# Attention and FP4 FFN on eight cores: rows normalised during the folding, weights loaded by GpSimd's queue, new last steps, even and odd folding

**Trace summary.** One profiled execution on the slowest core, in us unless ns is written; L12 is line 12 of the kernel. 1 busy time (PEld: TensorE's weight loads), 2 busy tenths in 40 slices (PEclk: granted clock), 3 DMA queues, 4 the chain that ended last, 5 costly groups with the idle time before them and its releaser, 6 DMA issues.

```text
span 3022.4 us, 44157 instructions; the slowest of 8 cores (3008.0 to 3022.4 us)
## 1 busy us (share of the span) xinstructions
PE 2873.5 (95%) x13688; PEld 1341.1 (44%) x13688; DVE 2582.3 (85%) x3778; ACT 990.0 (33%) x1059; POOL 643.0 (21%) x778
## 2 busy tenths in 40 slices
PE   7679999999999995999999999999999999999998
PEld 2234444444444442444444444444444444444443
DVE  4479999999999975888888889888888988888885
ACT  3167666666666661111111111111111111111110
POOL 0256555555545540000000000000000000000000
PEclk9889999999999997999999999999999999999999
DMA  8468767667777746232232232332332332322321
GB/s 242 102 154 177 173 157 157 152 149 159 155 168 169 168 107 218 68 78 71 69 78 65 75 78 63 77 72 68 77 70 71 75 71 72 75 71 69 78 64 44
DMA packets 566057, 325.38 MB, mean 108 GB/s; under 512 B 519104, under 2 KB 519104, under 8 KB 564800
## 3 DMA queue, kind: packets, MB, share of 16 engines
q1 hardware_dynamic: 546240, 253.34, 39.9%
q0 software_dynamic: 18432, 67.12, 5.5%
q10 hardware_dynamic: 1152, 2.10, 0.2%
HBM read 127.96 MB, written 78.64 MB: 68 GB/s over the span
## 4 chain that ended last, share of the span: by engine, by line
PE 71%; DVE 7%; issue 7%; ACT 5%; POOL 4%; DMA 4%; SPq 1%; DVEq 0%; ACTq 0%; POOLq 0%
PE psd L463 20%; PE psa L444 20%; PE psa L447 20%; PE psa L871 8%; PE psa L907 2%; POOL uu L615 2%; ACT uu L690 1%; DMA xqT<-xq 1%; DVE qbm L221 1%; DVE w L792 1%; POOL q L628 1%; DMA qraw<-wu 1%; ACT uu L697 1%; ACT uu L699 1%; ACT uu L701 1%
## 5 line engine op out<-in xcount | busy, mean ns | idle before, releaser
L444 PE MATMUL psa<-wgT,xqT 128*128 128x512 f16 (+1 forms) x3072 | 1090.2, 363 | 20.4 <-DMA xqT<-xq 17.1
L447 PE MATMUL psa<-wuT_sb,xqT 128*128 128x512 f16 (+1 forms) x3072 | 1086.3, 363 | 0.0
L338 ACT ACTIVATE sil<-psa 128x512 f32<-128x512 f32 (+1 forms) x384 | 215.1, 561 | 1422.8 <-PE psa L447 1415.6
L463 PE MATMUL psd<-wdT_sb,hqT 128*128 128x512 f16 x2816 | 619.9, 380 | 4.8 <-DMA hqT<-hq 4.8
L444 PEld LDWEIGHTS psa<-wgT,xqT 128*128 128x128 f16 x3072 | 301.4, 98 | 339.0 <-issue 27.1
L447 PEld LDWEIGHTS psa<-wuT_sb,xqT 128*128 128x128 f16 x3072 | 301.5, 98 | 317.1 <-issue 4.8
L463 PEld LDWEIGHTS psd<-wdT_sb,hqT 128*128 128x128 f16 x2816 | 275.9, 98 | 325.1 <-issue 7.5
L311 POOL DMA_DIRECT2D out<-xr x64 | 40.1, 626 | 1236.8 <-DVE xr L400 1216.2
L379 DVE TENSOR_TENSOR hf<-sil,psa 128x512 f32<-128x512 f32 (+1 forms) x384 | 245.2, 639 | 40.0 <-ACT sil L338 39.8
L871 PE MATMUL psa<-g_k,xlnT 128*128 128x512 f16 x1024 | 235.4, 384 | 41.7 <-DMA xlnT<-xln 40.3
L229 DVE TENSOR_TENSOR hn<-hf,hiv 128x1024 f16<-128x1024 f32 (+1 forms) x192 | 218.2, 1137 | 20.7 <-DVE hiv L227 0.9
(11 more groups left out here) (81 smaller groups left out, 3137.3 us busy)
## 6 DMA issues: line engine op xcount, KB each, us to landing
x<-x SPq DMA_DIRECT2D x64, 512.0 KB, 5.9
x2spill<-x POOLq DMA_DIRECT2D x64, 512.0 KB, 6.6
xr<-x2spill SPq DMA_DIRECT2D x64, 512.0 KB, 3.5
out<-xr POOLq DMA_DIRECT2D x64, 512.0 KB, 3.2
qraw<-wu SPq DMA_DIRECT2D x22, 512.0 KB, 5.5
qraw<-wg SPq DMA_DIRECT2D x22, 512.0 KB, 4.9
qraw<-wd SPq DMA_DIRECT2D x16, 512.0 KB, 5.2
wuT<-qT SPq DMA_DIRECT2D x22, 256.0 KB, 2.8
```

The costliest lines, as they stand in the source:

```text
L338: s.activation(sil[n % 3][:, 0:w], PSF(n)[:, 0:w], ACT.Silu).then_inc(s_sil, 1)
L444: pe.matmul(PSF(n)[:, 0:w], xqT[r][:, kk, :], WgT[:, kk * DFF + o: kk * DFF + o + w], start=(kk == 0), stop=(kk == 7))
L447: mm = pe.matmul(PSF(n)[:, 512:512 + w], xqT[r][:, kk, :], WuT[:, 8 * o + kk * w: 8 * o + (kk + 1) * w], start=(kk == 0), stop=(kk == 7))
L463: mm = pe.matmul(PSD[:, hh * 512:(hh + 1) * 512], hqT[r][:, gk, :], WdT[:, gk * D + hh * 512: gk * D + (hh + 1) * 512], start=(gk == 0), s ...
```

**Timings so far.**

| what | value |
|---|---|
| time, median of 3 runs | 3096.43 us (3036.65 to 3111.75) |
| the profiled execution: its time / its span | 3023.98 us / 3022.4 us |
| busy share: PE, DVE, ACT, POOL | 95%, 85%, 33%, 21% |
| `x<-x` load of 512 KB by SP, issue to landing | 5.9 us |
| `x2spill<-x` store of 512 KB by GpSimd, issue to landing | 6.6 us |

**Task.**

```python
def _layernorm(x, axis=-1, eps=1e-5):
    m = jnp.mean(x, axis=axis, keepdims=True)
    v = jnp.var(x, axis=axis, keepdims=True)
    return (x - m) / jnp.sqrt(v + eps)

def attn(x, Wq, Wk, Wv):                      # x (32, 2048, 1024), W (1024, 1024)
    q, k, v = (jnp.einsum('bsd,ed->bse', x, W) for W in (Wq, Wk, Wv))
    fk = jnp.fft.rfft(k, axis=-1); fk = fk / (jnp.abs(fk) + 1e-8)
    fq = jnp.fft.rfft(q, axis=-1); fq = fq / (jnp.abs(fq) + 1e-8)
    fkv = jnp.cumsum(fk * jnp.fft.rfft(v, axis=-1), axis=-2)
    return x + jnp.fft.irfft(fkv * jnp.conj(fq), n=1024, axis=-1)

def fp4_linear(x, w):                         # blocks of 16, scale = max / 6, E2M1 grid
    return jnp.einsum('bsk,nk->bsn', fp4_quant_dequant(x), fp4_quant_dequant(w))

def ffn(x, w_gate, w_up, w_down):             # (2816, 1024), (2816, 1024), (1024, 2816)
    h = jax.nn.silu(fp4_linear(x, w_gate)) * fp4_linear(x, w_up)
    return fp4_linear(h, w_down)

x = x + attn(_layernorm(x), Wq, Wk, Wv)
x = x + ffn(_layernorm(x), w_gate, w_up, w_down)
```

**Change tried.** Tiles 0 and 1 are normalised and transposed while the folding runs; six jobs instead of eight stand ahead of the loop, and its first two steps take two jobs each. F is even or odd about row 512, so W's rows c and 1024-c (the host hands the lower half in reversed order) are added and subtracted on VectorE, and the folding multiplies sums with cosines and differences with sines; row 512 is a product of its own. The up and down weights are loaded by GpSimd's queue instead of SyncE's. The last steps of attention and the first of the FFN are put in a new order.

```diff
-    NPRE = 8
+    NPRE = 6
+    NEX = 2
     def jobs_of(i):
...
-        return [NPRE + i] if NPRE + i < NW else []
+        js = [NPRE + 2 * i, NPRE + 2 * i + 1] if i < NEX else [NPRE + NEX + i]
+        return [j for j in js if j < NW]
-    PRO = max(NT - 2, NW - NPRE + 2)
-    NI = max(NT + 3, PRO + 3)
+    PRO = NT - 3
# sync
         qload(0)
         qload(1)
         xlT(0)
+        xlT(1)
         for j in range(NPRE):
+            qload(j + 2)
             qtrans(j)
             qstore(j)
-            qload(j + 2)
...
+            if i == PRO + 2:
+                xqtr(sp, 0)
+            if 1 <= i and i + 1 < NT:
+                xlT(i + 1)
...
-            if i == PRO + 2:
+            if i == NT:
                 sp.wait_ge(s_v, NT)
                 xrload(sp, 1)
                 xrload(sp, 2)
-                wu_load(sp)
-                xqtr(sp, 0)
# gpsimd
-        for j in jobs_of(-1)[:2]:
+        stats_xa(0)
+        stats_xa(1)
+        for j in jobs_of(-1):
             wq_scale(j)
-        stats_xa(0)
-        for j in jobs_of(-1)[2:]:
-            wq_scale(j)
-        for i in range(NI):
+        for i in range(NT + 2):
+            if i == NT:
+                g.wait_ge(s_v, NT)
+                wu_load(g)
...
         stats2(g, 1)
+        xstore(g, NT - 1)
+        g.wait_ge(s_inv, NT)
+        for i in range(NXA):
+            g.wait_ge(s_st[i], 16 * len(range(i, NT, NXA)))
+        wd_load(g)
# scalar
-        for n in range(16):
-            evac_g(n)
-        normx(0)
-        for n in range(16, 24):
+        for n in range(24):
             evac_g(n)
+            if n == 11:
+                normx(0)
+            if n == 15:
+                normx(1)
# vector
-            v.tensor_copy(W16[:, ec * D:(ec + 1) * D], wraw[i % 3][:]).then_inc(s_w16, 1)
+            v.tensor_tensor(We[ki % 2][:, c * D:(c + 1) * D], wf[i % 3][:], rev[:],
+                            ALU.add).then_inc(s_we, 1)
+            v.tensor_tensor(Wo[ki % 2][:, c * D:(c + 1) * D], wf[i % 3][:], rev[:],
+                            ALU.subtract).then_inc(s_wo, 1)
...
-        for i in range(16, 24):
-            wcast(i)
+        for i in range(8, 12):
+            if i == 8:
+                lnstat(0)
+            if i == 11:
+                lnstat(1)
+            wfold(i)
...
             for j in js[:1]:
                 wq_b(j)
+            for j in js[1:]:
+                wq_a(j)
+                wq_b(j)
# tensor: the folding of one block
-                for ec in range(8):
-                    for hh in range(2):
-                        mm = pe.matmul(PSA[n % 3][:, hh * 512:(hh + 1) * 512], ...)
+                for c in range(4):
+                    pe.matmul(ps[:, 0:512], even, F16b[:, c * D: c * D + 512], ...)
+                    pe.matmul(ps[:, 512:513], even, F16b[:, c * D + 512: c * D + 513], ...)
+                    pe.matmul(ps[:, 513:1024], odd, F16b[:, c * D + 513: (c + 1) * D], ...)
+                last = w5[ki][0:1, dc * 128:(dc + 1) * 128]
+                pe.matmul(ps[:, 0:512], last, F16b[0:1, 4 * D: 4 * D + 512], ...)
+                mm = pe.matmul(ps[:, 512:513], last, F16b[0:1, 4 * D + 512: 4 * D + 513], ...)
# tensor: the last steps
-        for i in range(NT + 2):
+        for i in range(NT):
...
+        gu(pe, 0, 0)
+        pe.wait_ge(s_eq, NT)
+        inverse(NT - 2)
+        cum(NT - 1)
+        gu(pe, 0, 1)
+        gu(pe, 0, 2)
+        inverse(NT - 1)
         ffn_tensor(pe)
# vector: the first tile of the FFN
         xstats(v, 1)
-        for t in range(NT):
+        hmul(0, 0)
+        hmul(0, 1)
+        xquant_a(v, 1)
+        hmul(0, 2)
+        x2(v, NT - 1)
+        xquant_b(v, 1)
+        hmul(0, 3)
+        hquant_a(0, 0)
...
+        for t in range(1, NT):
```

More of the change, by code:

```diff
@@ L105, in build @@
         F16b = S1("f16b", [128, 8 * D], F16)
-        W16a = S1("w16a", [128, 8 * D], F16)
-        wraw = [S1(f"wraw_{i}", [128, D]) for i in range(3)]
+        wf = [S1(f"wf_{i}", [128, D]) for i in range(3)]
+        wr0 = S1("wr0", [128, D])
+        wr = [S1(f"wr_{i}", [128, D]) for i in range(2)]
+        w5raw = S1("w5raw", [1, D])
     WgT = SB("wgT", [128, 8 * DFF], F16)
@@ L117, in build @@
         fkq = [SA(f"fkq_{r}", [128, 2, D], F16) for r in range(2)]
+        with contextlib.ExitStack() as scopeQ:
+            SQ_ = lambda n, s, d=F32: scopeQ.enter_context(nc.sbuf_tensor(n, s, d))
+            angb = [SQ_(f"angb_{r}", [128, D]) for r in range(2)]
+            mfs = [SQ_(f"mfs_{r}", [128, D], I16) for r in range(4)]
         qraw = [SA(f"qraw_{i}", [128, D]) for i in range(2)]
@@ L123, in build @@
             SP_ = lambda n, s, d=F32: scopeP.enter_context(nc.sbuf_tensor(n, s, d))
-            W16b = SP_("w16b", [128, 8 * D], F16)
-            angb = [SP_(f"angb_{r}", [128, D]) for r in range(2)]
-            mfs = [SP_(f"mfs_{r}", [128, D], I16) for r in range(4)]
+            We = [SP_(f"we_{r}", [128, 4 * D], F16) for r in range(2)]
+            Wo = [SP_(f"wo_{r}", [128, 4 * D], F16) for r in range(2)]
+            w5 = [SP_(f"w5_{r}", [1, D], F16) for r in range(3)]
         fv = [SA(f"fv_{r}", [128, D], F16) for r in range(2)]
@@ L172, in jobs_of @@
             return list(range(NPRE))
-        return [NPRE + i] if NPRE + i < NW else []
-    PRO = max(NT - 2, NW - NPRE + 2)
-    NI = max(NT + 3, PRO + 3)
+        js = [NPRE + 2 * i, NPRE + 2 * i + 1] if i < NEX else [NPRE + NEX + i]
+        return [j for j in js if j < NW]
+    PRO = NT - 3
+    assert NW - NPRE - NEX <= PRO - 1
     s_const, s_u, s_ang, s_sin = map(SEM, ("const", "u", "ang", "sin"))
     s_mf = [SEM(f"mf{i}") for i in range(4)]
-    s_wraw = [SEM(f"wraw{i}") for i in range(3)]
-    s_w16, s_gpe, s_g, s_r16 = map(SEM, ("w16", "gpe", "g", "r16"))
+    s_wf = [SEM(f"wf{i}") for i in range(3)]
+    s_wr0 = SEM("wrz")
+    s_wr = [SEM(f"wr{i}") for i in range(2)]
+    s_w5r = SEM("w5r")
+    s_we, s_wo, s_w5, s_z0 = map(SEM, ("we", "wo", "w5", "z0"))
+    s_gpe, s_g, s_r16 = map(SEM, ("gpe", "g", "r16"))
     s_aT = SEM("aT")
@@ L258, in xqtr, with wu_load, wd_load @@
         sp.dma_start_transpose(xqT[t % 2][:], xq[t % 2][:]).then_inc(s_xqT[t % 2], 16)
-    def wu_load(sp):
+    def wu_load(g):
         for j, (o, w) in enumerate(JCH):
-            sp.dma_start(WuT[:, 8 * o:8 * (o + w)], h_wuT[:, 8 * o:8 * (o + w)]).then_inc(s_wu[j], 16)
+            g.dma_start(WuT[:, 8 * o:8 * (o + w)], h_wuT[:, 8 * o:8 * (o + w)]).then_inc(s_wu[j], 16)
+    def wd_load(g):
+        for m, (o, w) in enumerate(SEC):
+            g0, g1 = o // 128, (o + w) // 128
+            g.dma_start(WdT[:, g0 * D:g1 * D], h_wdT[:, g0 * D:g1 * D]).then_inc(s_wd[m], 16)
     def ffn_sync(sp):
@@ L272, in hT @@
                                    hq[(3 * t + m) % 2][:, 0:w]).then_inc(s_hqT[t % 2][m], 16)
[L274 to L282, removed]
         for t in range(NT):
@@ L306, in stats2, with xstore @@
                         ALU.mult).then_inc(s_rs2, 1)
+    def xstore(g, t):
+        g.wait_ge(s_x2, t + 1)
+        g.dma_start(h_x2[row(t):row(t) + 128, :], x_sb[t % NXA][:]).then_inc(s_st[t % NXA], 16)
     def ffn_gpsimd(g):
@@ L338, in silu @@
             s.activation(sil[n % 3][:, 0:w], PSF(n)[:, 0:w], ACT.Silu).then_inc(s_sil, 1)
-        xnorm(s, 1)
         for t in range(NT):
@@ L343, in ffn_scalar @@
                 silu(t, j)
-                if j == 2 and t + 2 < NT:
+                if j == 0 and t == 0:
+                    xnorm(s, 1)
+                if j == (4 if t == 0 else 2) and t + 2 < NT:
                     xnorm(s, t + 2)
@@ L369, in xquant_b, with inv_dst, x2 @@
         quant_b(v, xn[:], xsd, xq[t % 2][:], D, s_xqz, 7 * t)
+    def inv_dst(t):
+        return PSA[(4 * t + 11) % 3] if t < NT - 1 else PSD
+    def x2(v, t):
+        i = t % NXA
+        v.wait_ge(s_inv, t + 1)
+        v.wait_ge(s_xa, t + 1)
+        v.scalar_tensor_tensor(x_sb[i][:], inv_dst(t)[:], INV_N2, x_sb[i][:], ALU.mult,
+                               ALU.add).then_inc(s_x2, 1)
     def ffn_vector(v):
@@ L402, in ffn_vector @@
         xstats(v, 1)
-        for t in range(NT):
+        hmul(0, 0)
[6 more added lines that the diff above has]
+        hquant_a(0, 0)
+        hmul(0, 4)
+        hquant_b(0, 0)
+        xstats(v, 2)
+        hmul(0, 5)
+        hquant_a(0, 1)
+        hquant_b(0, 1)
+        hquant_a(0, 2)
+        hquant_b(0, 2)
+        for t in range(1, NT):
             if t >= 2:
@@ L438, in gu @@
             pe.wait_ge(s_wu[j], 16)
-        if n < 3:
+        if n < 2:
             pe.wait_ge(s_x2, NT - 2 + n)
+        elif n == 2:
+            pe.wait_ge(s_ev, NT)
         else:
@@ L460, in down @@
                 pe.wait_ge(s_res, t)
+            else:
+                pe.wait_ge(s_x2, NT)
             for gk in range(22):
@@ L469, in ffn_tensor @@
             for j in range(NJ):
-                if t + j > 0 or PRO >= NT:
+                if t > 0 or j > 2:
                     gu(pe, t, j)
@@ L535, in sync @@
```

(153 more changed lines are left out.)

**Outcome.** The kernel now needs 1.0% more time.

The changed kernel is slower by 1%: the ratio to the kernel before is 1.0102, 95% interval 1.007 to 1.0134. Its profiled execution takes 3052.13 us (before 3023.98), its cores 3034.5 to 3050.6 us (before 3008.0 to 3022.4). In some executions of any of these kernels a die (four of the eight cores) runs at a lower granted clock and longer, so the medians over all executions (3059.53 and 3066.54 us) say little, and ratios, spans and medians of a die here are of undisturbed runs or cores.

What follows compares the result with a forecast made beforehand. Where the change acts, the kernel was taken to be bound by waits, not an engine's rate. Gains of 34 us at the start and 25 at the seam, together 59 off 3030, were to give 2980 us, range 2945 to 3050.

Steps and rivals of the forecast that it cites:

- still ends at about 77 us: At the start, the weights' arrival was to end at about 77 us as before, when the first quantising job can start.
- The start's gain of 34 us: Tiles 0 and 1 projected inside the job phase, tile 2 from about 145 instead of 181.49: about 34 us gained.
- a step with two jobs: In the loop's next step after the start, two jobs were to give some 3 us of the gain back.
- the halved folding saves little by itself: At the start, folding 4,604 columns for 8,192 per block was to save little, since the weights' arrival sets the first job.
- The seam's gain of 25 us: Between attention and FFN about 36 us are lost; about 11 us were to be left, a gain of 25 us.
- the transpose no longer queues behind the weights: At the seam, the first FFN transpose (17.64 us before) was no longer to be queued behind the weights.
- the first weight chunk: At the seam, the first weight chunk was still to arrive some 4 us late.
- 5 to 8 us: At the seam, what the last rows' transposes and the down weights together may cost.
- gate and up blocks now fill the waits: At the seam, these blocks were to fill TensorE's two waits, 22 us before.
- weights and transposes starving each other at the seam: Weights on GpSimd's queue against transposes for 12 MB: 60 us net, about 3090; slower by over 2% had chance 0.07.

**Why the prediction was wrong.**

It forecast 2980 us, a gain of 59 us: 34 at the start and 25 at the seam. The kernel became 1% slower, some 28 us by the profiled spans. (The forecast of 2980 is also not the sum as written: 59 us off the 3030 it names is 2971.)

**The main cause: a load of 127 rows.** The step that failed was that the weights' arrival "still ends at about 77 us". The prediction took this time over from the kernel before, and the bytes are indeed the same. But the folding into even and odd rows brought in a load of 127 rows per weight, and such a load ran on one DMA engine: 25 GB/s where up to 366 had moved just before, and the next loads stood behind it; SyncE took 14.02 us over an issue that is 0.33 us elsewhere. The first of the jobs that quantise the FFN's weights, with which VectorE goes on after the folding, went from 77.42 to 140.09 us. The new order won part of that back: 28.3 us of delay were left at attention's last carry, and 28.2 us at the end of the span. With those rows loaded as 112 and 15, and nothing else changed, the first job starts at 82.0 us and the changed kernel takes 2988 us instead of 3043 in the median of its cores, 26 us less than the kernel before. Such a load of 127 rows, put alone into the kernel before, made that 1.7% slower (ratio 1.017, 1.0092 to 1.0247). The Trainium skill states the rule in "DMA: Bandwidth & Descriptors", section "Why a DMA increments its semaphore by 16 and not by 1": a copy uses the largest number of engines up to 16 that divides the slowest dimension of both its sides, here the rows, and 127 partitions are its own example for one engine. The trace agrees: while only this load was left, the DMA share was 0.07, about one of 16 engines. By that rule the load in two parts uses 16 and 15 engines; it took 6.8 to 10.1 us to land.

**The start's gain of 34 us was otherwise nearly right.** The step was that two tiles normalised during the folding, and fewer jobs ahead of the loop, let TensorE project earlier. Tile 2 was to be projected 67.6 us after the first job (77.4 to 145); it took 65.7 us in the changed kernel and 68.6 us with the load cut in two, against 104.1 us before. With the load cut in two tile 2 starts at 150.63 and tile 3 at 170.65, the latter 26.6 us ahead of the kernel before (197.26). The missing 7 us are a first job 4.6 us later than assumed, one more us up to tile 2, and a step with two jobs that lasts 20.0 us where 18 to 19 were assumed (15.8 before and some 3 for the second job).

**That the halved folding saves little by itself** fits what was measured: with the load cut in two TensorE had little more than half the columns to fold (4,609 per block by the code, not the prediction's 4,604, for 8,192), and the first job still started at 82.0 us, no earlier than before. No run has the halved folding alone.

**The seam's gain of 25 us came out as 0.8 us** on the slowest core of each run (87.87 to 87.08 us from attention's last carry to the first `down` of the FFN) and 2.7 us in the mean of all cores. That "the transpose no longer queues behind the weights" held for the first FFN transpose, and the first weight chunk was late by about what was assumed (4.58 us for 4). That transpose landed in 3.1 us instead of 22.0, but it was also issued 7 us ahead of the first load. The steps that failed were two others. The prices of the last rows' transposes and of the down weights, "5 to 8 us", were too small: the transpose of tile 62's w, which attention's last-but-one `inverse` takes, was issued among the loads of the up weights (5.8 MB from GpSimd's queue), landed after 22.8 us and cost TensorE 12.38 us. The first transpose of h, the input of `down`, issued behind the down weights, landed after 16.7 us and held VectorE up for 2.83 us. Another queue was no protection: holding the loads back until these two had landed cut tile 62's to 4.2 us and removed its wait, and moved part of the loss to the next transpose. That gave 6.4 us at the seam of one core and 5.0 us in the mean of all. And "gate and up blocks now fill the waits" left out VectorE: TensorE ran out of blocks and waited 13.90 us while VectorE worked through its own order of quantising, and with the transpose of h in time it still waited 13.0 us behind VectorE in two parts, on a core where it had been 15.3. The same page of the Trainium skill, "Issuing engines are not separate DMA queues", says that DMAs of all issuing engines end up on the same 16 engines and interleave; the landing times agree that the queues share them. What the waits behind VectorE cost in time stays open: no run here changed VectorE's order or took the loads away.

**The opposite outcome was named for the wrong place.** The prediction let a slower kernel come from weights and transposes starving each other at the seam, at 60 us net. The weights do hold the transposes up there, but the seam lost nothing against before; the loss was at the start, for which the prediction named no rival.

With the load cut in two and the loads held back the kernel takes 0.9899 of the time before (0.9844 to 0.9953), 2987.07 us at best. That this is close to the forecast 2980 is luck: the gain is some 32 us by the medians of the cores, of the forecast 59 (25 to 27 at the start, 7 at the seam), and the kernel before takes 3020 to 3024 us in its fastest executions, not the 3030 that the prediction started from. The start's sum was about right without the odd transfer, the seam's was not, and the odd transfer decided the outcome.

**What to carry to other kernels.**

Look at the row count of every new DMA as well as at its bytes: an odd row taken off a tile left 127 rows on one of sixteen engines, and cutting them into 112 and 15 repaired it. When a transfer is moved to another queue, ask what it still shares: a short transpose behind megabytes of loads came with the last of them here, so issue the transposes that the next step waits for first; holding the loads until they have landed helped too, but only in part, since the next transpose then met the loads. And read how long the engine that is waited for was idle itself: of a wait of 13.90 us behind VectorE only 2.83 us came from a transfer, and moving the transfer left most of the wait.

**What the runs showed of the hardware.**

- A load of 127 rows of 4 KB moved 23 to 29 GB/s at a DMA share of 0.06 to 0.07 and took 26 to 30 us from its issue to its use. Loads of 128 rows landed in a median of 5.3 to 6.5 us in the kernel before, and of 11.5 to 18.4 us in the changed kernel beside such loads. The issue of the next load took 14.02 us in place of 0.33.
- The same 127 rows as 112 and 15 landed in 6.8 to 10.1 us.
- A DMA transpose, 3.1 us alone, landed after 22.8 and 16.7 us behind 5.8 MB of loads in another engine's queue, and after 22.0 us behind 5.8 MB in its own.
- TensorE came back at half clock after such a wait: after 12.38 us of idleness the granted clock was 0.50 for the next 2 us (1184.3 to 1186.3), the lower of its two levels, and the 16 matmuls of `inverse` took 5.20 us instead of 3.62.
